# Wide attention: the output product in fp16 halves, its low half on VectorE, and the transposed scores moved up

**Profiler page.** One profiled execution on the slowest core, in us unless ns is written; L12 is line 12 of the kernel. 1 busy time (PEld: TensorE's weight loads), 2 busy tenths in 40 slices (PEclk: granted clock), 3 DMA queues, 4 the chain that ended last, 5 costly groups with the idle time before them and its releaser, 6 DMA issues. The chain is left out here.

```text
span 1880.7 us, 51323 instructions
## 1 busy us (share of the span) xinstructions
PE 1508.9 (80%) x17752; PEld 1015.1 (54%) x17783; DVE 1216.7 (65%) x2844; ACT 1166.5 (62%) x2291; POOL 922.1 (49%) x894
## 2 busy tenths in 40 slices
PE   3698996699985989659928999999955599954886
PEld 2365664344432666434416888888832366643664
DVE  4476774677774778566756777777645577857332
ACT  3266676455543999657756777777652499962342
POOL 3366776122223988613344444444421388964553
PEclk7799997799995999679959999999977599966999
DMA  5222210000003322010000000000001423231110
GB/s 169 79 65 56 67 47 1 6 1 0 0 7 94 95 81 73 2 45 0 0 5 2 3 3 3 3 3 3 3 6 49 138 81 89 64 91 31 41 51 16
DMA packets 73007, 73.95 MB, mean 39 GB/s; under 512 B 9984, under 2 KB 66278, under 8 KB 72560
## 3 DMA queue, kind: packets, MB, share of 16 engines
q1 hardware_dynamic: 69696, 65.06, 12.0%
q0 software_dynamic: 3120, 6.30, 1.2%
HBM read 40.79 MB, written 25.62 MB: 35 GB/s over the span
## 5 line engine op out<-in xcount | busy, mean ns | idle before, releaser
L1214 POOL TENSOR_TENSOR work<-work 128x512 f16<-128x512 f32 x384 | 435.1, 1159 | 152.9 <-ACT work L1052 138.2
L1126 DVE TENSOR_REDUCE work<-bank 128x4 f16<-128x512 f32 x384 | 257.9, 691 | 66.4 <-PE bank L971 64.1
L1051 ACT ACTIVATE work<-bank 128x512 f16<-128x512 f32 x384 | 243.6, 634 | 86.9 <-PE bank L983 80.3
L1052 ACT ACTIVATE work<-bank 128x512 f32<-128x512 f32 x384 | 244.8, 637 | 0.0
L786 POOL TENSOR_TENSOR work<-work 128x512 f16<-128x512 f32 x128 | 147.6, 1158 | 177.6 <-ACT work L653 176.5
L1601 POOL TENSOR_TENSOR work<-work 128x512 f16<-128x512 f32 x72 | 83.3, 1157 | 263.2 <-ACT work L1595 263.2
L1534 PE MATMUL bank<-xnT,stacks 128*128 (+1 forms) x744 | 202.6, 384 | 8.2 <-DVE work L1613 4.9
L971 PE MATMUL bank<-stacks 128*128 128x512 f16 x384 | 150.8, 395 | 31.0 <-DMA stacks<-in_k_rows 21.3
L1587 ACT ACTIVATE work<-bank 128x512 f32<-128x512 f32 x160 | 95.3, 597 | 109.3 <-PE bank L1534 109.0
L998 PE MATMUL bank<-stacks,work 128*128 128x9 f16 x1536 | 152.7, 168 | 8.3 <-POOL work L1214 6.4
L983 PE MATMUL bank<-work,stacks 128*128 128x128 f16 x1536 | 151.7, 222 | 0.5
(11 more groups left out here) (283 smaller groups left out, 3945.4 us busy)
## 6 DMA issues: line engine op xcount, KB each, us to landing
heads<-work SPq DMA_DIRECT2D x144, 128.0 KB, 2.4
stacks<-heads SPq DMA_DIRECT2D x192, 96.0 KB
work<-ctxT SPq DMA_DIRECT2D x24, 256.0 KB, 3.6
X<-in_x SPq DMA_DIRECT2D x4, 512.0 KB, 6.9
stacks<-in_ctx SPq DMA_DIRECT2D x4, 512.0 KB, 6.3
W_ffn<-in_F_up SPq DMA_DIRECT2D x1, 2048.0 KB, 7.5
W_ffn<-in_F_down SPq DMA_DIRECT2D x1, 2048.0 KB, 11.7
rows<-X SPq DMA_DIRECT2D x1, 2048.0 KB, 9.3
```

The source lines that it names most:

```text
L1051: act.activation(Phi[:, quad, :], ps[:], ACT.Exp, scale=scale)
L1052: act.activation(P32[:, quad, :], ps[:], ACT.Exp, scale=scale).then_inc(s["exp_done"], 1)
L1126: dve.tensor_reduce(dst, PS[quad % 2][:].rearrange("p (h k) -> p h k", h=4), AX, ALU.max).then_inc(s["max_done"], 1)
L1214: pool.tensor_tensor(Plo[:, quad, :], P32[:, quad, :], Phi[:, quad, :], ALU.subtract).then_inc(s["plo_pool"], 1)
```

**Timings so far.**

| | before |
|---|---|
| median of 3 runs | 1882.71 us |
| the profiled execution | 1882.64 us, span 1880.7 us |
| TensorE / ScalarE / VectorE / GpSimd busy in the span | 1508.9 / 1166.5 / 1216.7 / 922.1 us |
| output product (L617) | first matmul at 1031.6 us, last at 1368.4 us |
| between 1120 and 1180 us: TensorE / VectorE / ScalarE / GpSimd busy | 59.82 / 46.29 / 46.04 / 27.88 of 60 us |
| granted TensorE clock in that stretch | 1.00 |

**Task.**

```python
def _L2_xattn_ref(x, context, ln_gamma, ln_beta, w_q, w_kv, w_out, b_out, gate):
    xn = _layernorm(x, ln_gamma, ln_beta)
    q = (xn @ w_q).reshape(B, SQ, 16, 64)
    k, v = jnp.split(context @ w_kv, 2, axis=-1)      # each reshaped to 16 heads of 64
    attn = jax.nn.softmax(jnp.einsum('bqhd,bkhd->bhqk', q * SCALE, k), axis=-1)
    out = jnp.einsum('bhqk,bkhd->bqhd', attn, v).reshape(B, SQ, 1024)
    out = out @ w_out + b_out
    return out * jnp.tanh(gate[0])
...
x = x + jnp.tanh(g_xattn[2]) * _L2_xattn_ref(...)
```

**Change tried.** The output of attention, transposed, is kept as two fp16 halves: ScalarE stores the high half, and VectorE, at the end of its step, subtracts it from the PSUM bank for the low half; the bank then comes free after VectorE. The output product becomes three fp16 matmuls per chunk of 128 (24 in place of 8 fp32 ones). The output weights are split into halves with the other three weights, ahead of the stage, and the gate, once multiplied into them, is now applied where the result is added to x. On TensorE the transposed scores go directly behind the scores, ahead of the key projection and the transposition of the maxima; ScalarE's order is as before.

```diff
@@ tensor
             def project_out(b):
-                pe.wait_ge(s["ot_stored"], 2 * b + 2)
+                pe.wait_ge(s["lo_ot"], 2 * b + 2)
                 ps = free("yt", 2 * b + 1)
                 for c in range(nchunk):
-                    last = pe.matmul(ps[:, 0:128], oT[:, b % 2, c, :], wo[:, c, :], start=(c == 0), stop=(c == nchunk - 1))
+                    for i, (x, y) in enumerate(((0, 0), (0, 1), (1, 0))):
+                        last = pe.matmul(ps[:, 0:128], oT[:, b % 2, x, c, :], w16["wo"][:, y, 128 * c:128 * c + 128],
+                                         start=(c == 0 and i == 0), stop=(c == nchunk - 1 and i == 2))
...
             for t in STEPS_OF:
                 if ok(t):
                     scores(t)
+                if ok(t - ST):
+                    scoresT(t - ST)
                 if ok(t + AHEAD):
                     project("k", t + AHEAD)
                 if t % 2 == 0 and ok(t - MAX_T):
                     turn_max((t - MAX_T) // 2)
-                if ok(t - ST):
-                    scoresT(t - ST)
                 if ok(t + AHEAD):
                     project("q", t + AHEAD)
@@ scalar, store_out
-                act.copy(oT[:, b % 2, 4 * i:4 * i + 4, :], bank("ot", p)[:].rearrange("p (c t) -> p c t", c=4)).then_inc(s["ot_stored"], 1)
+                act.copy(oT[:, b % 2, 0, 4 * i:4 * i + 4, :], bank("ot", p)[:].rearrange("p (c t) -> p c t", c=4)).then_inc(s["ot_stored"], 1)
@@ vector
+            def low_out(p):
+                b, i = divmod(p, 2)
+                dve.wait_ge(s["ot_stored"], p + 1)
+                hi, lo = (oT[:, b % 2, x, 4 * i:4 * i + 4, :] for x in range(2))
+                dve.tensor_tensor(lo, bank("ot", p)[:].rearrange("p (c t) -> p c t", c=4), hi, ALU.subtract).then_inc(s["lo_ot"], 1)
...
-                dve.tensor_tensor(X[:, b, :], X[:, b, :], bank("yt", 2 * b + 1)[:, 0:128], ALU.add).then_inc(s["x_done"], 1)
+                dve.scalar_tensor_tensor(X[:, b, :], bank("yt", 2 * b + 1)[:, 0:128], cols[:, l, 6:7], X[:, b, :],
+                                         ALU.mult, ALU.add).then_inc(s["x_done"], 1)
...
                     normalise(2 * (t - PV) + 1)
+                if ok(t - TURN):
+                    low_out(t - TURN)
@@ split_att_weights
-            dve.tensor_scalar(w["wo"], w["wo"], cols[:, 2, 6:7], None, ALU.mult).then_inc(att_w_lo, 1)
+            dve.tensor_scalar(cols[:, 2, 6:7], cols[:, 2, 6:7], 1.0 / W_SCALE, None, ALU.mult).then_inc(att_w_lo, 1)
```

More of the change, by code:

```diff
@@ L447, in wide_attention @@
         wq, wk, wv = (W_att.take([inner], F32) for _ in range(3))
-        wo = W_att.take([nchunk, D], F32)
         w16 = att_halves()
@@ L470, in wide_attention @@
                  "rec_done", "o_done", "ot_ready", "ot_stored", "yt_ready", "x_done", "ones_set", "kp_ready", "qp_ready",
-                 "v_ready", "hi_k", "hi_q", "hi_v", "lo_kq", "lo_v", "in_hi", "in_lo", "row_ready", "row_set", "x_biased"]
+                 "v_ready", "hi_k", "hi_q", "hi_v", "lo_kq", "lo_v", "in_hi", "in_lo", "lo_ot", "row_ready", "row_set", "x_biased"]
         s = {n: phase_sem("att", n) for n in names}
@@ L510, in bank_before @@
                             "q": ("lo_kq", 2 * q + 2), "v": ("lo_v", q + 1), "p0": ("o_done", 2 * q + 1), "p1": ("o_done", 2 * q + 2),
-                            "ot": ("ot_stored", q + 1), "mt": ("mt_stored", q // 2 + 1), "yt": ("x_done", q // 2 + 1)}[one]
+                            "ot": ("lo_ot", q + 1), "mt": ("mt_stored", q // 2 + 1), "yt": ("x_done", q // 2 + 1)}[one]
                 n -= 6
@@ L1259, in stacks_tail_take @@
     def stacks_tail_take():
-        W_ffn.restart(W_ffn.size - 2 * 8 * 128 * 4)
-        return W_ffn.take([2, 8, 128], F32)
+        W_ffn.restart(W_ffn.size - 2 * 2 * 8 * 128 * 2)
+        return W_ffn.take([2, 2, 8, 128], FP16)
     def att_halves():
         W_ffn.restart(8 * 1024)
-        return {n: W_ffn.take([2, 1024], FP16) for n in ("wq", "wk", "wv")}
+        return {n: W_ffn.take([2, 1024], FP16) for n in ("wq", "wk", "wv", "wo")}
     def split_att_weights():
```

**Outcome.** New time over old: 1.0032, so close to no change.

The changed kernel takes 1889.25 us (median of 10 runs, 1883.1 to 1890.42) against 1882.83 us for the kernel before, measured beside it: ratio 1.0032, 95% interval 1.0024 to 1.0041. It is slower, as forecast, by 6.4 us; the forecast was 12 us, and 1889.25 us lies inside the range that was given.

A forecast was written before the change was run, and what follows sets the result against it. TensorE was to bound odd steps (6.09 us), the loop even ones (5.69 us): 0.37 us more per pair, 11 us over some 29 pairs, plus 2 us hand-overs, less 1 us at the end: 1895 us, 8 in 10 between 1879 and 1903 us.

The forecast's parts named there:

- the fp16 product is cheaper by 0.43 us a pair: Output product on TensorE: 24 fp16 matmuls take about 1.36 us, against 1.95 us in fp32, some 0.16 us of it drain.
- VectorE has room for the subtraction: VectorE in each step: the added subtraction costs about 0.65 us and should fit in 1.3 us free.
- the even step becomes 5.69 us by the loop: Even step: one round through transposed scores, key projection, its high half and exponentials takes 5.69 us; TensorE alone needs 4.89 us.
- forecast 1.0, 0.88 and 3.81 us: Loop's parts: transposed scores 1.0 us, key projection's start to its high half 0.88 us, from there to last exponential's end 3.81 us.
- TensorE needs 6.09 us in the odd step: Odd step, with the output product: TensorE's own work takes 6.09 us and covers the loop's 5.43 us.
- 11.78 us: Forecast length of a pair of steps: 6.09 us odd plus 5.69 us even, 0.37 us longer than before.
- hand-overs between the engines add about 2 us: Whole stage: passing work between engines adds about 2 us to the 11 us from some 29 full pairs.
- the shorter pairs at the end give 1 us back: End of the stage: pairs there are shorter, which takes 1 us off the forecast loss.
- The way to the other side that was named: Unseen slack in the loop keeps TensorE the bound, giving 1868 us; chance of faster by over 0.2% was 0.17.

**Why the prediction was right in direction and twice too large.**

The main cause of the loss is the new place of the transposed scores together with ScalarE's unchanged order. The stage is counted in pairs of steps, an even and an odd one; the odd one also has the output product. ScalarE takes the high half of the key projection before the exponentials. With the projection now behind the transposed scores, which wait for the exponentials of the step before, all of this goes round in one loop: 5.63 us in every even step, where TensorE's own work is about 4.57 us (4.87 us from transposed scores to transposed scores, 0.30 us of it a wait, once ScalarE's order is changed too). That the loop does it was shown from three sides. The order moved alone, in the kernel before, cost 16 us (1899.03 against 1883.05 us). The order put back in the changed kernel gave 1869.13 us, 20 us less than the change. And with TensorE's new order kept, but the first exponentials ahead of the high half on ScalarE, the kernel took 1860.13 us, 29 us less.

Point by point:

- **That the fp16 product is cheaper by 0.43 us a pair: right.** With the old order put back, and so the loop open, a pair took 10.96 us in place of 11.41 us: 0.45 us.
- **That VectorE has room for the subtraction: right inside the stage.** Without the subtraction the pair stayed at 11.50 us. Left out of the sum was that the subtraction stands in the chain of the last batches, where TensorE waited 2.14 and 1.40 us for it (1.41 and 0.68 us for ScalarE's store without it). Without it the kernel took 1884.64 us, 4.6 us less than the change, 3.9 us of it between the first and the last product. Of these 3.9 us, 1.2 us is one product that took 2.71 us in place of 1.50 us at a granted clock of 0.50.
- **That the even step becomes 5.69 us by the loop: right, 5.63 us.** The terms hold one by one (forecast 1.0, 0.88 and 3.81 us): 0.99 us from the transposed scores to the key projection, 0.88 us to its high half, 3.71 us to the end of the last exponential, 0.05 us back. The Trainium skill ("PSUM — Partial Sum Buffer", section "Engine vs sequencer instructions") says that ScalarE's queue is strictly first in, first out. The trace agrees: the first exponential started 1.45 us after its input was complete, behind a high half whose projection came later.
- **That TensorE needs 6.09 us in the odd step: the term that failed, 5.87 us.** The 6.09 us is what the blocks of the old order give: in the kernel before 6.58 us pass between the transposed scores around the output product (1153.58 to 1160.16 us), less 0.43 us for the cheaper product and 0.06 us for the transposition of the maxima, which moves into the even step.

```profile
1153.58 0.34 PE L581 MATMUL bank<-stacks 64*128 64x128 f16 x6
...
1160.16 0.34 PE L581 MATMUL bank<-stacks 64*128 64x128 f16 x6
```

But the new order itself shortens TensorE's list. In the old order the 64-row scores, the 128-row key projection, the 64-row transposed scores and the 128-row query projection alternate, and the key projection starts 0.43 us after the scores in an odd step; in the new order the transposed scores start 0.23 us after them, and the 24 projection matmuls run on without a gap. In the run with the exponentials first a pair took 10.74 us, 0.30 us of it TensorE's wait for an exponential (0.53 us from scores to transposed scores in place of 0.23 us), so about 10.44 us of work, against 10.96 us in the old order. The pair came to 5.63 + 5.87 = 11.50 us, not 11.78 us: 0.09 us longer than before, not 0.37 us. The 0.28 us, 0.22 us of it from the odd step, are about 8 us of the forecast over 29 pairs. The Trainium skill ("TensorEngine Tiling (Array Packing)", section "Key Properties") says that changing the tiling mode drains TensorE; that fits the gaps here, but the drain was not measured by itself.

- **That hand-overs between the engines add about 2 us and the shorter pairs at the end give 1 us back: wrong at the end, and the filling of the pipeline was put at nothing.** The full pairs, of which there are 27, explain about 2.5 us (27 x 0.09) of the loss. The hand-over in the loop, 0.05 us, is already inside the 5.63 us. From the first scores of the stage to the first output product 40.70 us passed, where 38.57 us had: 2.1 us lost while the pipeline fills. That is the order's doing as well: with the order moved alone it was 40.89 us, with the old order put back in the changed kernel 38.57 us. At the end another 2.1 us were lost (341.4 us from first to last product, 336.8 us before, less the 2.5 us of full pairs). So 4.2 us were lost at the two ends, where the forecast had 1 us for ends and hand-overs together: an error of 8 us was partly made up by one of about 3 us, which is luck.
- **What these sums don't cover.** In the profiled execution the stage's first scores started 1.0 us later than before. So did the last tile of the layer norm ahead of the changed part, which starts between 978.40 and 980.00 us in the traces of the six kernels whatever was changed behind it, so this is not counted as a price of the change. The fourth weight that is split, in place of scaled (VectorE 4.63 + 0.14 us where it was 3.50 + 0.75 us), cost 0.5 us at first, and this was regained before the first scores: the first 48 projection matmuls took 4.06 us where they had taken 4.56 us, at a granted clock that rose from 0.50 to 1.00 sooner (about 2.6 us after they began, where it had been about 3.7 us). The last product came 7.8 us later than before, the whole profiled execution took 6.8 us longer; where about 1 us came back behind the stage was not followed.

The way to the other side that was named, slack in the loop so that all of the saving arrives at 1868 us, did not come about; it is what the kernel does once the loop is open (1869.13 us).

**What to carry to other kernels.**

When one engine's list is reordered, follow each engine's list in program order and look for a new round: an engine that takes its work in a fixed order turns "A before B" on one engine and "B before A" on another into a loop, whose sum of durations then bounds the step. Reorder the consumer with the producer: the same move of the transposed scores cost time with ScalarE's old order and gained time once ScalarE took the exponentials first. When the bound is worked out for the new order, size the blocks anew, since gaps between blocks depend on their neighbours, and count the filling and emptying apart from the steady steps.

**What the runs showed of the hardware that was not expected.**

Placing matmuls of 64 rows next to each other, and those of 128 rows next to each other, took about 0.5 us out of a pair of steps (10.96 to about 10.44 us of TensorE's work) with the same matmuls.

Near the end of the stage a wait of TensorE was followed by a fall of its clock: after 2.14 us without work TensorE went on at the full clock for about 1.3 us (1368.66 to 1370), then the granted clock stood at 0.50 (of 2.4 GHz, so 1.2 GHz) between 1370 and 1372 us, and 24 matmuls that take 1.50 us elsewhere took 2.71 us. The wait alone doesn't decide it. With the exponentials first on ScalarE the same wait of 2.14 us was followed by the same fall (0.50 between 1343 and 1344 us, and the product took 2.73 us). With the old order put back the same wait of 2.14 us was not: the granted clock stayed at 1.00 from 1350 to 1358 us, and the product took 1.50 us. In the run without the subtraction the wait was 1.41 us, and the product took 1.50 us at a granted clock of 1.00. What makes the difference stays open.
